# Conditioned adapter and mixture of experts on 8 cores: x and beta transposed in PSUM, expert 1 split before expert 0 is multiplied, three more half experts with split down products

## The edit

The new preamble keeps x + beta out of the VectorE step: TensorE writes their transpose to the PSUM banks, and adds the normalised part as a product of `centered` with a diagonal matrix of `rstd` (made from `ident`: tile 0 on VectorE, tile 1 on ScalarE). The two copies to `x2T` go to one engine each, and the fp32r high part is one copy out of SBUF. Expert 1's gate and up weights are loaded first; both of its high parts and one low part are made in the preamble. The fillers go from 14 ahead of the transposes to 8 ahead of and 4 behind the diagonal products. The split down products are now those of experts 2, 4, 6, 7 and of the first half of 8. For the last half, ScalarE makes the high part of the half before it ahead of its silu.

```diff
-    WARM, FILL = 16, 14
-    SPLIT_DOWN = [2, 4, 6]
+    WARM, FILL, FILL_COPY = 16, 8, 4
+    SPLIT = [4, 5, 8, 9, 12, 13, 14, 15, 16]
+    SPLIT_DOWN = sorted({g // HALVES for g in SPLIT})
...
+            load_gate_up(1)
             load_gate_up(0)
-            for e in range(1, EX):
+            load_down(0)
+            for e in range(2, EX):
...
# ScalarE
+            weight_high(1, 0)
             act.wait_ge(s_gamma_ps, 1)
             (copy of gamma_tok)
-            for t in range(TT):
-                (wait s_x2T_ps; x2T[t] <- x2T_ps[t])
-            for t in range(TT):
-                (x2T_hi[t] <- x2T_ps[t])
+            weight_high(1, 1)
+            act.wait_ge(s_ident, 1)
+            act.wait_ge(s_rstd, 1)
+            nc.scalar.activation(diag[:, 1, :], ident[:, :], ACT.Copy, scale=rstd[:, 1:2]).then_inc(s_diag_act, 1)
+            act.wait_ge(s_x2T_ps, 1)
+            nc.scalar.activation(x2T[:, 0:P], x2T_ps[0][:, 0:P], ACT.Copy).then_inc(s_x2T, 1)
+            act.wait_ge(s_x2T, TT)
+            nc.scalar.activation(x2T_hi[:, :], x2T[:, :], ACT.Copy).then_inc(s_x2hi, 1)
             input_high(1)
-            weight_high(1, 0)
             silu_of(0)
-            weight_high(1, 1)
             silu_of(1)
...
             for g in range(2, G):
+                if g == G - 1:
+                    h_high(g - 1)
                 silu_of(g)
-                if split_half(g - 1) is not None:
+                if split_half(g - 1) is not None and g < G - 1:
                     h_high(g - 1)
# VectorE
-            for t in range(TT):
-                (x2[t] = centered[t] * rstd[t] + xbeta_ps[t])
+            nc.vector.tensor_scalar(diag[:, 0, :], ident[:, :], rstd[:, 0:1], None, ALU.mult).then_inc(s_diag, 1)
+            weight_low(1, 0)
+            dve.wait_ge(s_x2T_ps, TT)
+            nc.vector.tensor_copy(x2T[:, P:N], x2T_ps[1][:, 0:P]).then_inc(s_x2T, 1)
             scale_input(0)
             scale_input(1)
             (x2T_lo)
-            weight_low(1, 0)
+            weight_low(1, 1)
             input_low(1)
             product_of(0)
-            weight_low(1, 1)
             product_of(1)
...
+            h_low(G - 2)
             dve.wait_ge(s_down, G - NH)
# TensorE
             for t in range(TT):
-                nc.tensor.matmul(out, onehot[:, tok], tables_in[:, 0, :], start=True, stop=False)
-                mm = nc.tensor.matmul(out, x_in[:, tok], ident[:, :], start=False, stop=True)
+                nc.tensor.matmul(x2T_ps[t][:, 0:P], tables_in[:, 0, :], onehot[:, tok], start=True, stop=False)
+                nc.tensor.matmul(x2T_ps[t][:, 0:P], ident[:, :], x_in[:, tok], start=False, stop=False)
             busy(FILL)
             for t in range(TT):
-                pe.wait_ge(s_x2, t + 1)
-                nc.tensor.transpose(x2T_ps[t][:, 0:P], x2[:, t, :], ident[:, :]).then_inc(s_x2T_ps, 1)
+                pe.wait_ge(s_centered, t + 1)
+                pe.wait_ge(s_diag if t == 0 else s_diag_act, 1)
+                nc.tensor.matmul(x2T_ps[t][:, 0:P], centered[:, t, :], diag[:, t, :], start=False, stop=True).then_inc(s_x2T_ps, 1)
+            busy(FILL_COPY)
```

More of the change, by code:

```diff
@@ L66, in adapter_moe @@
         dn_raw = sb("dn_raw", [P, EX, F])
-        gu_hi = sb("gu_hi", [P, EX, 2, F], F32R)
-        gu_lo = sb("gu_lo", [P, EX, 2, F], F32R)
+        gu_hi = sb("gu_hi", [P, EX - 1, 2, F], F32R)
+        gu_lo = sb("gu_lo", [P, EX - 1, 2, F], F32R)
         at = [0, N, N + LA, N + LA + B * E, N + LA + B * E + KA, N + LA + B * E + KA + B, small.shape[1]]
@@ L92, in adapter_moe @@
         centered = sb("centered", [P, TT, D])
-        x2 = sb("x2", [P, TT, D])
+        diag = sb("diag", [P, TT, P])
         x2T = sb("x2T", [P, N])
@@ L120, in adapter_moe @@
         fill_ps = gate_ps[0]
-        xbeta_ps = spare_ps
-        x2T_ps = [down_ps, up_ps[0]]
+        x2T_ps = [down_ps, spare_ps]
         assert KA == len(hid_ps) and TT == len(y_ps)
@@ L147, in adapter_moe @@
         s_hid_b2 = sem("s_hid_b2")
-        s_xbeta = sem("s_xbeta")
         s_y = sem("s_y")
@@ L154, in adapter_moe @@
         s_centered = sem("s_centered")
-        s_x2 = sem("s_x2")
+        s_diag = sem("s_diag")
+        s_diag_act = sem("s_diag_act")
         s_x2T_ps = sem("s_x2T_ps")
@@ L190, in split_half, with split_cols @@
         def split_half(g):
-            e, half = divmod(g, HALVES)
-            return SPLIT_DOWN.index(e) * HALVES + half if e in SPLIT_DOWN else None
+            return SPLIT.index(g) if g in SPLIT else None
+        def split_cols(e):
+            return slice(0, F) if HALVES * e + 1 in SPLIT else slice(0, F // HALVES)
         def up_bank(g, k):
@@ L249, in _ @@
                 nc.scalar.activation(hid[0:n, i, :], hid_ps[i][0:n, 0:N], ACT.Relu, bias=b1_in[0:n, i:i + 1]).then_inc(s_hid, 1)
-            act.wait_ge(s_gamma_ps, 1)
-            nc.scalar.activation(gamma_tok[:, :, :].rearrange("p t d -> p (t d)"), gamma_ps[:, 0:TT * D],
-                                 ACT.Copy).then_inc(s_gamma, 1)
-            for t in range(TT):
-                act.wait_ge(s_x2T_ps, t + 1)
-                nc.scalar.activation(x2T[:, t * P:(t + 1) * P], x2T_ps[t][:, 0:P], ACT.Copy).then_inc(s_x2T, 1)
-            for t in range(TT):
-                nc.scalar.activation(x2T_hi[:, t * P:(t + 1) * P], x2T_ps[t][:, 0:P], ACT.Copy).then_inc(s_x2hi, 1)
             def silu_of(g):
@@ L268, in weight_high @@
                 act.wait_ge(s_gu[e], 16)
-                nc.scalar.activation(gu_hi[:, e, m, :], gu_raw[:, e, m, :], ACT.Copy).then_inc(s_whi, 1)
+                nc.scalar.activation(gu_hi[:, e - 1, m, :], gu_raw[:, e, m, :], ACT.Copy).then_inc(s_whi, 1)
             def input_high(e):
@@ L276, in down_high @@
                 act.wait_ge(s_dn[e], 16)
-                nc.scalar.activation(dn_hi[:, SPLIT_DOWN.index(e), :], dn_raw[:, e, :], ACT.Copy).then_inc(s_dhi, 1)
+                cols = split_cols(e)
+                nc.scalar.activation(dn_hi[:, SPLIT_DOWN.index(e), cols], dn_raw[:, e, cols], ACT.Copy).then_inc(s_dhi, 1)
             def h_high(g):
@@ L282, in h_high @@
                 if n >= NS:
-                    e, half = divmod(n - NS, HALVES)
-                    act.wait_ge(s_down, SPLIT_DOWN[e] * HALVES + half + 1)
+                    act.wait_ge(s_down, SPLIT[n - NS] + 1)
                 nc.scalar.activation(h_hi[:, n % NS, :], h[:, g % NH, :], ACT.Copy).then_inc(s_hhi, 1)
+            weight_high(1, 0)
+            act.wait_ge(s_gamma_ps, 1)
+            nc.scalar.activation(gamma_tok[:, :, :].rearrange("p t d -> p (t d)"), gamma_ps[:, 0:TT * D],
+                                 ACT.Copy).then_inc(s_gamma, 1)
+            weight_high(1, 1)
[6 more added lines that the diff above has]
+            nc.scalar.activation(x2T_hi[:, :], x2T[:, :], ACT.Copy).then_inc(s_x2hi, 1)
             input_high(1)
-            weight_high(1, 0)
             silu_of(0)
-            weight_high(1, 1)
             silu_of(1)
@@ L343, in _ @@
                                                in1=gamma_tok[:, t, :], op0=ALU.subtract, op1=ALU.mult).then_inc(s_centered, 1)
-            dve.wait_ge(s_centered, TT)
-            dve.wait_ge(s_xbeta, 1)
+            dve.wait_ge(s_ident, 1)
             dve.wait_ge(s_rstd, 1)
-            for t in range(TT):
-                nc.vector.scalar_tensor_tensor(out=x2[:, t, :], in0=centered[:, t, :], scalar=rstd[:, t:t + 1],
-                                               in1=xbeta_ps[:, t * D:(t + 1) * D], op0=ALU.mult, op1=ALU.add).then_inc(s_x2, 1)
+            nc.vector.tensor_scalar(diag[:, 0, :], ident[:, :], rstd[:, 0:1], None, ALU.mult).then_inc(s_diag, 1)
             def scale_input(e):
@@ L360, in weight_low @@
                 dve.wait_ge(s_whi, split_of(e, m))
-                nc.vector.tensor_tensor(gu_lo[:, e, m, :], gu_raw[:, e, m, :], gu_hi[:, e, m, :].bitcast(F32),
+                nc.vector.tensor_tensor(gu_lo[:, e - 1, m, :], gu_raw[:, e, m, :], gu_hi[:, e - 1, m, :].bitcast(F32),
                                         ALU.subtract).then_inc(s_wlo, 1)
@@ L375, in down_low @@
             def down_low(e):
-                n = SPLIT_DOWN.index(e)
+                n, cols = SPLIT_DOWN.index(e), split_cols(e)
                 dve.wait_ge(s_dhi, n + 1)
-                nc.vector.tensor_tensor(dn_lo[:, n, :], dn_raw[:, e, :], dn_hi[:, n, :].bitcast(F32),
+                nc.vector.tensor_tensor(dn_lo[:, n, cols], dn_raw[:, e, cols], dn_hi[:, n, cols].bitcast(F32),
                                         ALU.subtract).then_inc(s_dlo, 1)
@@ L390, in _ @@
             scale_input(1)
-            dve.wait_ge(s_x2hi, TT)
+            dve.wait_ge(s_x2hi, 1)
             nc.vector.tensor_tensor(x2T_lo[:, :], x2T[:, :], x2T_hi[:, :].bitcast(F32), ALU.subtract).then_inc(s_x2lo, 1)
-            weight_low(1, 0)
+            weight_low(1, 1)
             input_low(1)
             product_of(0)
-            weight_low(1, 1)
             product_of(1)
@@ L474, in _ @@
```

(23 more changed lines are left out.)

## The computation

```python
# layer 0: an adapter chosen by the language of the batch element
w1, w2 = W1[lang], W2[lang]
hid = relu(einsum('bsh,bha->bsa', x, w1) + b1[lang])
y = x + einsum('bsa,bah->bsh', hid, w2) + b2[lang]
normed = (y - mean(y)) * rsqrt(var(y) + 1e-5)
x = x + normed * gamma[lang] + beta[lang]            # called x2 below
# layer 1: 8 experts and a shared one, D = 128, F = 512, all of them on all tokens
g = einsum('bsd,edf->ebsf', x, Wg); u = einsum('bsd,edf->ebsf', x, Wu)
outs = einsum('ebsf,efd->ebsd', silu(g) * u, Wd)
expert = einsum('be,ebsd->bsd', gates, outs)
shared = (silu(x @ Sg) * (x @ Su)) @ Sd
out = x + (1 - sg) * expert + sg * shared
```

## The kernel as it stood

| | before |
|---|---|
| time, median of 3 (lowest to highest) | 58.55 us (58.41 to 58.6) |
| the profiled execution: its time, and its span on the slowest core | 58.85 us, 57.2 us |
| spans of the 8 cores | 55.4 to 57.2 us, granted clock 0.995 to 1.000 |
| busy | TensorE 52.5 us (92%), VectorE 38.2 (67%), ScalarE 29.8 (52%) |
| chain that ended last | TensorE 85%, DMA 6%, VectorE 1%, ScalarE 1% |
| 25.50 to 34.30 us (four halves) | TensorE busy 8.80 of 8.80 us, VectorE 8.14, ScalarE 6.64 |
| 43.10 to 54.60 us | TensorE busy 11.41 of 11.50 us, VectorE 6.08, ScalarE 4.31 |
| the 9 loads of gate and up weights, issue to landing | 6.1 us least, 11.2 median, 17.3 most; the first is issued at 2.0 us |
| copy of gamma on ScalarE | starts at 10.08 us |

### Profiler output for the unedited kernel

The page is one execution under the profiler, slowest core; times in us unless marked ns, Lnnn a source line. Parts: engine busy times, 40 slices in busy tenths (PEclk is TensorE's granted clock), DMA queues, the critical chain, the costliest instruction groups (busy, mean ns, idle before and its releaser), DMA issues.

```text
span 57.2 us, 1222 instructions; the slowest of 8 cores (55.4 to 57.2 us)
## 1 busy us (share of the span) xinstructions
PE 52.5 (92%) x361; PEld 47.9 (84%) x361; DVE 38.2 (67%) x82; ACT 29.8 (52%) x60; POOL 2.7 (5%) x12
## 2 busy tenths in 40 slices
PE   2998999987999999999999999999999999999900
PEld 2765699966898999999999999999999999999700
DVE  0205364647499999699899699899699894133220
ACT  0072060215996675855986947888848652413000
POOL 4710000400000000000000000000000000000000
PEclk9999999999999999999999999999999999999999
DMA  0299999999999799999500000000000000000002
GB/s 0 61 306 171 212 311 334 296 266 341 316 186 415 255 362 318 352 389 251 193 16 0 11 0 0 0 0 0 0 0 0 0 11 0 0 0 0 6 0 92
DMA packets 3050, 7.83 MB, mean 137 GB/s; under 512 B 346, under 2 KB 612, under 8 KB 3044
## 3 DMA queue, kind: packets, MB, share of 16 engines
q1 hardware_dynamic: 3024, 7.74, 44.6%
q10 hardware_dynamic: 20, 0.01, 0.1%
HBM read 7.62 MB, written 0.13 MB: 135 GB/s over the span
## 4 chain that ended last, share of the span: by engine, by line
PE 85%; DMA 6%; issue 1%; DVE 1%; ACT 1%; DVEq 0%; ACTq 0%
PE down_ps L533 18%; PE up_ps L487 7%; PE gate_ps L487 7%; PE gate_ps L488 7%; PE gate_ps L489 7%; PE up_ps L489 6%; DMA small_in<-in_small 6%; PE up_ps L488 6%; PE gate_ps L436 4%; PE gate_ps L497 3%; PE up_ps L508 3%; PE gate_ps L429 3%; PE down_ps L489 3%; PE down_ps L487 3%; PE down_ps L488 2%
## 5 line engine op out<-in xcount | busy, mean ns | idle before, releaser
L265 ACT ACTIVATE silu<-gate_ps 128x512 f32<-128x512 f32 x18 | 10.7, 597 | 11.5 <-PE gate_ps L489 10.6
L365 DVE TENSOR_TENSOR h<-up_ps,silu 128x512 f32<-128x512 f32 (+1 forms) x18 | 12.1, 674 | 6.1 <-ACT silu L265 6.0
L533 PE MATMUL down_ps<-h,dn_raw 128*128 128x256 f32 x48 | 12.0, 379 | 0.0
L361 DVE TENSOR_TENSOR gu_lo<-gu_raw,gu_hi 128x512 fp32r<-128x512 f32 x16 | 10.9, 688 | 0.8 <-ACT gu_hi L269 0.8
L487 PE MATMUL gate_ps<-x2T_hi,gu_hi 128*128 128x256 f32 x32 | 10.9, 340 | 0.0
L269 ACT ACTIVATE gu_hi<-gu_raw 128x512 fp32r<-128x512 f32 x16 | 9.8, 621 | 0.0
L533 PEld LDWEIGHTS down_ps<-h,dn_raw 128*128 128x128 f32 x48 | 8.4, 190 | 0.7
L488 PE MATMUL gate_ps<-x2T_hi,gu_lo 128*128 128x256 f32 x32 | 9.0, 280 | 0.0
L489 PE MATMUL gate_ps<-x2T_lo,gu_hi 128*128 128x256 f32 x32 | 8.9, 279 | 0.0
L487 PE MATMUL up_ps<-xs_hi,gu_hi 128*128 128x256 f32 x31 | 8.8, 283 | 0.1
L489 PE MATMUL up_ps<-xs_lo,gu_hi 128*128 128x256 f32 x31 | 8.7, 281 | 0.0
(11 more groups left out here) (88 smaller groups left out, 68.4 us busy)
## 6 DMA issues: line engine op xcount, KB each, us to landing
gu_raw<-in_gate_up SPq DMA_DIRECT2D x9, 512.0 KB, 11.2
dn_raw<-in_down SPq DMA_DIRECT2D x9, 256.0 KB, 13.0
small_in<-in_small SPq DMA_DIRECT2D x1, 329.5 KB, 3.7
w_in<-in_w SPq DMA_DIRECT2D x1, 192.0 KB, 3.7
outT<-result SPq DMA_DIRECT2D x1, 128.0 KB, 1.8
tables_in<-in_tables ACTq DMA_DIRECT2D x1, 10.0 KB
```

The source lines that it names most:

```text
L265: nc.scalar.activation(silu[:, g % NP, :], gate_ps[g % NP][:, :], ACT.Silu).then_inc(s_silu, 1)
L361: nc.vector.tensor_tensor(gu_lo[:, e, m, :], gu_raw[:, e, m, :], gu_hi[:, e, m, :].bitcast(F32), ALU.subtract).then_inc(s_wlo, 1)
L365: nc.vector.tensor_tensor(h[:, g % NH, cols], up_bank(g, k)[:, cols], silu[:, g % NP, cols], ALU.mult).then_inc(s_h, 1)
L533: mm = nc.tensor.matmul(down_ps[:, 0:N], dn_raw[:, e, d], h[:, g % NH, k * N:(k + 1) * N], start=g == 0 and k == 0, stop=g == G - 1 and k ...
```

## Timing with the edit

The kernel now needs 0.76% less time.

The changed kernel takes 58.22 us (median of 20 runs) against 58.5 us for the kernel before in the same comparison. The ratio is 0.9924, with a 95% interval of 0.9899 to 0.9949, which is 0.44 us faster (0.30 to 0.59). Slow runs (the cores of one die longer at a lower granted clock, or the run more than 1.5% above the fastest of its kernel) are left out of the ratio, not of the medians. The forecast was 57.55 us, in a range of 57.1 to 58.2, and 1.0 us faster. So it went the way that was forecast, and brought less than half of it. The profiled execution took 58.09 us, its slowest core (4) has a span of 56.6 us, and the granted clock was 1.0 on all cores.

What follows compares the result with a forecast made beforehand. The prediction took TensorE to bound the kernel from its first gate product to the last down product. Savings of 0.3 (start), 0.25 (gap) and 0.48 us (down products) sum to 1.0 us, giving 57.55 us, range 57.1 to 58.2.

Steps and rivals of the forecast that it cites:

- What bounds the kernel: First gate product to last down product: TensorE bounds with hardly a gap, holding 85% of the chain of waits.
- The down products: Down products of three more halves, split: six steps of 0.12 us, 0.71 against 0.87 each; 0.48 us saved.
- The start: Preamble: 8 fillers, diagonal products near 11.8 us, copies side by side; gate product at 12.95, not 13.24; 0.3 us saved.
- The gap: Half 2, last gate to first up product: earlier split of expert 1's up weights closes a gap of 0.25 us.
- Late weights: Preamble: expert 1's weights landing at 12 us make the split hold back the gamma copy; 2.5 us delay, 60.0 us.

## Looking back

### Why the prediction was partly wrong

Predicted were 57.55 us, 1.0 less than before; measured were 58.22 and 0.44 less. The main cause: three more halves of experts have their down product split into fp32r products of a high and a low part (a half is half of an expert's width, numbered 0 to 17). They were to save 0.48 us and save 0.06 at full clock, because VectorE stands still for 0.4 us at a fixed place of its instruction stream. The change moved the product of half 16 behind that place, and the last split halves wait for what follows from it. With one more idle wait on VectorE, which puts the standstill where VectorE waits anyway, the stretch from the first down product to the end falls from 36.05 to 35.68 us, on the six cores that kept full clock in two runs. With the three halves plain again it is 36.11 us on four such cores, as in the kernel before.

- **What bounds the kernel.** The prediction had TensorE as the bound from its first gate product on. That held: it is 86% of the chain after, and the stretches that the change shortened shortened the time (0.48 us by the stretches, 0.44 by the ratio).
- **The down products, 0.48 us: the step that failed.** A split half is indeed six steps of 0.12 us against 0.87 for a plain one. At a granted clock of 0.81, where TensorE is the later one, the split gave 0.75 us (41.71 to 40.96), as a plain half costs 1.06 there and a split one 0.80. But the prediction asked only whether h of the last half is ready in time, and judged VectorE by its share of busy time, 6.08 of 11.50 us. The two halves ahead of it need h, its high part on ScalarE and its low part on VectorE in turn, 0.14 us ahead of TensorE's turn. On a core at full clock with the extra wait, half 15 had 0.30 us to spare there and half 16 only 0.03 (low parts done at 49.79 and 50.76, down products at 50.23 and 50.94). The standstill puts both 0.37 us later: half 15 comes 0.07 us too late and half 16 0.34 against its undisturbed turn, and a first step after a wait takes 0.07 more. Together that is 0.41 of the 0.42 us of idle TensorE (what half 15 loses lies inside the 0.34), and it is in no busy share.
- **What the standstill is.** In all six kernels that were profiled, VectorE's instructions 58 and 59, and 186 and 187 (numbered from 0) are parted by at least 0.44 us, though 186 and 187 are not the same operations in all of them. One more wait ahead of 186 moved the operations by one place, and the late product was on time; one more wait behind 187 left the product late by the same 0.4 us. An 8 KB transfer on the instruction queue follows the later place by about 1.1 us from instruction 186 on, but no transfer follows the earlier one so closely (3.2 us at least behind instruction 59). So that it is the loading of instructions is argued and not shown; the place and the cost are shown. The Trainium skill, Runtime: NRT & Kernel Launch, section Instruction fetch mechanics, has the sequencer fetch the next page while it executes the current one, in blocks of 256 instructions, and calls the cost of a boundary mostly hidden. Here the two places are 128 recorded instructions apart. If they are such boundaries, the cost is not hidden: the pair takes 0.44 us where it otherwise takes 0.07, and the measurement decides.
- **The start, 0.3 us predicted, 0.08 measured: a second step, mis-sized.** The prediction had fewer fillers let the diagonal products start 1.15 us after `rstd` starts (11.8 against 10.65), 0.22 us apart, with two copies side by side behind them. The fillers did hold the transposes back, as it said: with 8 fillers ahead and 4 behind as the only change to the kernel before, the first gate product came 0.21 us earlier after `rstd`. The new diagonal products then lost 0.13 us of it. They start hardly earlier after `rstd` than the transposes can (1.24 and 1.54 us, against 1.31 and 1.56), and the second result is copied 0.53 us after its start, against 0.40. The two copies side by side gained next to nothing: on one engine they were 0.17 us apart before, and 0.26 with fewer fillers, as far as their transposes. The mis-sized terms: the first product starts 1.24 us after `rstd` starts and not 1.15, the second 0.30 us behind it and not 0.22, and from there to the gate product it takes 0.97 and not 0.93. What sets the 0.30 us was not tried; the diagonal of the second product was done 0.34 us before it started, so it was not the wait for it.
- **The gap, 0.25 us predicted, 0.34 measured.** The mechanism held: the split of expert 1's weights was done in time. The first up product of half 2 had started 0.37 us after the last gate product and now starts 0.11 behind it, and some 0.08 more came from the products right behind.
- **Late weights, the way to a slower kernel.** The prediction named late weights of expert 1 as the main danger. It happened in small: on core 1, expert 1's weights landed so late that the split held the copy of gamma until 9.83 us, and the first gate product came 0.4 us later than on the others.

```profile
9.29 0.63 ACT L264 ACTIVATE gu_hi<-gu_raw 128x512 fp32r<-128x512 f32 x1 [2.02 <-DMA gu_raw<-in_gate_up]
9.83 0.37 ACT L284 ACTIVATE gamma_tok<-up_ps 128x256 f32<-128x256 f32 x1
```

That core was not the slowest one (56.1 of 56.6 us). Of the 48 cores in the six profiled executions of kernels that split expert 1 early, 10 were late in the stretch from `rstd` to the first gate product, by 0.24 to 1.18 us; of the 16 in the two executions with the old order none was. What this costs the median was not measured by itself.

### What to carry to other kernels

Before splitting or moving work near the end, follow the operand that the shortened product needs through all its engines, and compare the end of each step with the turn of the bound engine; a share of busy time doesn't show a chain of three short hops, and here it had 0.03 us to spare at best. When an operation starts long after the releaser that its row names has ended, look for a standstill tied to the count of instructions on that engine: here it sat at the same number in all six kernels, and one idle instruction more ahead of it moved it into a wait. When a product replaces an element-wise step and a transpose, count from its start to the first copy of its result, and try the cheap part (here the fillers) alone.

### What was not expected of the hardware

VectorE stood still for about 0.4 us at two places 128 recorded instructions apart, 0.44 to 0.48 us between instructions that otherwise follow each other in 0.07, at the same numbers in all kernels and on all cores. Only where the extra wait put the later place into a wait for silu is it not seen by itself (1.36 to 1.66 us between the two).

The granted clock differed between kernels on one chip. There the kernel before kept 0.994 to 1.0 on all cores in seven runs, and two kernels with the new preamble fell to about 0.88 on two to all eight cores in each of ten runs. In the comparison of the changed kernel with the kernel before, two of its 20 runs took 64.63 and 63.97 us with cores 0 and 1 at 0.88, and no run of the kernel before took more than 60.59. On core 0 in the run with the extra wait behind the standstill the clock was 1.0 up to 14 us of the span, 0.89 from 14 to 20, and 0.81 after (columns: stretch, busy us of each engine and instructions, granted clock, DMA share, GB/s):

```profile
0.00:14.00 14.00, 12.33 (x75) 9.81 (x76) 6.56 (x24) 5.53 (x12) 2.67 (x12) 1.00 0.82 234
14.00:20.00 6.00, 6.00 (x37) 5.55 (x37) 4.47 (x10) 3.71 (x8) 0.00 (x0) 0.89 1.02 324
20.00:60.00 40.00, 38.59 (x259) 36.91 (x257) 30.28 (x56) 23.47 (x46) 0.00 (x0) 0.81 0.18 62
```

TensorE had worked without a gap from 14 to 20 us. That alone doesn't tell the cores apart: in a run with the extra wait ahead of the standstill, TensorE was busy for all of 20 to 50 us on core 0 at 0.82 and on core 4 at 1.00. The lower clock costs some 5 us where it happens (the stretch from the first down product to the end is 40.96 us and not 35.68). Which part of the change makes it more frequent, or whether it is chance, was not tried.
